# Six chained GpSimd clears behind every four indirect transfers, in a fused mixture-of-experts, attention and feed-forward kernel

## What was changed

A tile `pause` of 128 x 128 float32, which nothing reads, is added, with a semaphore. The helper `rest()` clears it six times on GpSimd; each clear waits until the one before it is done. It is called behind every fourth scatter, behind every group of slot gathers (four transfers, three in the last group of a half), and behind every fourth gather of expert rows. That is 8, 28 and 32 calls, 68 in all, or 408 clears.

```diff
+        pause = sb("pause", [P, P])
...
+        paused = sem("paused")
...
+            rests = 0
+
+            def rest():
+                nonlocal rests
+                for _ in range(6):
+                    if rests:
+                        pool.wait_ge(paused, rests)
+                    g.memset(pause[:], 0.0).then_inc(paused, 1)
+                    rests += 1
+
             def scatter_a(b, lo=0, hi=2 * NT):
...
                     g.indirect_dma_start(xs_a, bass.IndirectOffsetOnAxis(ap=idx_a[:, 1, k, t:t + 1].bitcast(U32), axis=0),
                                          wide[:, i, j, 0:P], None).then_inc(scat, 16)
+                    if jk % 4 == 3:
+                        rest()
...
             def gather_slots(q):
...
+                rest()
 
             def gather(ys, idx, b):
...
+                    if j % 2:
+                        rest()
...
             def gather_b(b, lo=0, hi=2 * NT):
...
+                    if jk % 4 == 3:
+                        rest()
```

## The computation

```python
x = x + moe_a(layernorm(x), ctx)        # 8 experts, top 2, routed by ctx; relu, hidden width 512
x = x + moe_b(layernorm(x))             # 16 experts in 4 groups, 2 groups kept, top 4; silu(w1)*w3, width 128
x = x + attention(layernorm(x), ctx)    # 16 heads of 8, keys and values of ctx, strictly causal mask
x = x + 0.5 * dense(layernorm(x) * gamma + beta)   # dequantised 128 -> 512 -> 128, silu
```

## The kernel as it stood

| | |
|---|---|
| measured time | 844.64 us (843.67 to 845.67) |
| profiled execution, its own time | 853.06 us |
| profiled execution, span | 851.0 us |
| TensorE busy | 753.6 us, 89% of the span |
| VectorE busy | 636.0 us, 75% |
| ScalarE busy | 503.3 us, 59% |
| GpSimd busy | 399.7 us, 47%, in 462 instructions |
| mean granted TensorE clock | 0.951 |
| GpSimd's share of the chain that ended last | 12% |

### Its profile

One profiled execution on the slowest core, in us unless ns is written; L12 is line 12 of the kernel. 1 busy time (PEld: TensorE's weight loads), 2 busy tenths in 40 slices (PEclk: granted clock), 3 DMA queues, 4 the chain that ended last, 5 costly groups with the idle time before them and its releaser, 6 DMA issues.

```text
span 851.0 us, 17576 instructions
## 1 busy us (share of the span) xinstructions
PE 753.6 (89%) x5374; PEld 578.5 (68%) x5374; DVE 636.0 (75%) x1875; ACT 503.3 (59%) x990; POOL 399.7 (47%) x462
## 2 busy tenths in 40 slices
PE   6589999898988896988789999788999998997897
PEld 4467888787877686877678888544555554554675
DVE  5969765575587486769868787678888888894896
ACT  2746666566744555875466776345555555554896
POOL 5356776176002767510267770346775344555000
PEclk9689999999989899999899999989999999999899
DMA  9395688773113229211225220244555454441011
GB/s 308 108 304 186 217 288 256 254 232 88 46 32 96 69 59 365 57 30 46 67 64 155 78 66 26 69 116 119 145 134 141 124 161 125 123 116 40 12 38 50
DMA packets 96496, 106.55 MB, mean 125 GB/s; under 512 B 12724, under 2 KB 70468, under 8 KB 95127
## 3 DMA queue, kind: packets, MB, share of 16 engines
q1 hardware_dynamic: 76856, 78.04, 29.1%
q0 software_dynamic: 8608, 18.22, 8.3%
q10 hardware_dynamic: 10944, 9.18, 3.9%
HBM read 69.21 MB, written 36.18 MB: 124 GB/s over the span
## 4 chain that ended last, share of the span: by engine, by line
PE 43%; DVE 14%; POOL 12%; issue 8%; ACT 4%; DMA 2%; SPq 0%; DVEq 0%; POOLq 0%; ACTq 0%
POOL yg L657 5%; PE y_ps L2165 3%; PE y_ps L2066 3%; PE hid_ps L2051 2%; PE hid_ps L2141 2%; PE hid_ps L2153 2%; PE hid_ps L2142 2%; POOL xr L648 2%; PE tr_ps L2221 2%; PE hid_ps L2035 2%; PE y_ps L1936 2%; DVE negmax L1333 2%; POOL rstd L789 1%; PE y_ps L297 1%; PE hid_ps L2037 1%
## 5 line engine op out<-in xcount | busy, mean ns | idle before, releaser
L648 POOL DMA_INDIRECT xr<-b_tokens,idx_sb x70 | 67.3, 962 | 120.6 <-DVE idx_sb L909 97.8
L1936 PE MATMUL y_ps<-region,hh 128*128 x312 | 85.7, 352 | 9.6 <-DVE hl L1145 9.1
L1333 DVE TENSOR_REDUCE negmax<-hid_ps 128x4 f32<-128x512 f32 x128 | 85.7, 682 | 8.9 <-PE hid_ps L2142 8.5
L1145 DVE TENSOR_TENSOR hl<-hid_ps,hh 128x512 fp32r<-128x512 f32 x78 | 53.8, 689 | 47.6 <-ACT hh L1576 43.1
L657 POOL DMA_INDIRECT yg<-a_rows,idx_a x64 | 61.5, 961 | 39.7 <-issue 39.7
L679 POOL DMA_INDIRECT yg<-b_rows,idx_b x64 | 61.8, 965 | 37.9 <-issue 35.6
L2066 PE MATMUL y_ps<-region,hh 128*128 x280 | 76.3, 349 | 0.1
L2142 PE MATMUL hid_ps<-region 128*128 128x512 f32 x128 | 76.1, 596 | 0.0
L1570 ACT ACTIVATE zb<-hid_ps 128x512 f32<-128x512 f32 x78 | 46.4, 595 | 45.5 <-PE hid_ps L1916 43.7
L1668 ACT ACTIVATE sg<-hid_ps 128x512 f32<-128x512 f32 x70 | 41.8, 597 | 51.4 <-PE hid_ps L2037 49.7
L1936 PEld LDWEIGHTS y_ps<-region,hh 128*128 128x128 f32 x312 | 60.7, 194 | 15.6 <-issue 15.3
(11 more groups left out here) (359 smaller groups left out, 2313.3 us busy)
## 6 DMA issues: line engine op xcount, KB each, us to landing
region<-k_strips SPq DMA_DIRECT2D x128, 64.0 KB
region<-k_strips SPq DMA_DIRECT2D x32, 256.0 KB, 3.0
region<-hl SPq DMA_DIRECT2D x128, 64.0 KB
k_strips<-k_halves SPq DMA_DIRECT2D x24, 256.0 KB
region<-nought SPq DMA_DIRECT2D x6, 1024.0 KB, 13.8
a_rows<-yo SPq DMA_DIRECT2D x20, 256.0 KB, 2.9
b_rows<-yo SPq DMA_DIRECT2D x18, 256.0 KB, 2.1
staged<-a_w_in SPq DMA_DIRECT2D x16, 256.0 KB, 6.2
```

The source lines that it names most:

```text
L648: g.indirect_dma_start(xr[:, q % 3, j * RB:j * RB + w], None, src, bass.IndirectOffsetOnAxis(ap=rows.bitcast(U32), axis=0)).then_inc(x_til ...
L1333: v.tensor_reduce(negmax[:, s % 2, b, :], hid_ps[b % 2][:].rearrange("p (i k) -> p i k", i=HG), AX, ALU.max, negate=True).then_inc(c_max, 1)
L1936: t.matmul(y[:, c0:c0 + 2 * P], hh[:, n % 2, cs], w2a[:, bass.ds(e * (2 * FA) + c * 2 * P, 2 * P)], start=c == 0, stop=False)
```

## Forecast, written ahead of the run

TensorE is busy 89% of the span, but GpSimd's fixed order decides when it gets its next rows in four stretches. The terms, with attention, sum to 53 us, less 3 us for overlap, giving 895 us, range 868 to 925.

## On the chip

The kernel now needs 8.1% more time.

The kernel with the clears takes 915.24 us (910.31 to 917.99, ten runs) against 845.93 us for the kernel before (843.67 to 850.79, ten runs): 69.3 us more, a ratio of 1.0809 with a 95% interval of 1.0781 to 1.0837. The profiled execution took 912.96 us itself, with a span of 910.0 us. The profiled execution of before, at 853.06 us, was slower than all ten timed ones, so the two traces are only 59.0 us apart. Stretches are compared in the traces, and totals by the medians.

The account below looks back on a forecast made before the run.

Parts of the forecast that it names:

- its first term: Layer A's scatters and their landing, ahead of the loads of A's second half: 15 us lost.
- A call costs 1.6 us, 68 calls 110 us: GpSimd, whole kernel: six clears make about 1.6 us per call, 68 calls about 110 us, much of it where GpSimd idles.
- Scatters and their landing, 15 us: Layer A: 12 calls make the scatters land about 19 us later; TensorE has about 5 us in hand; 15 us lost.
- The 24 row gathers behind it, 10 us: From 166 us to the power at 196.23: 24 gathers back to back, with 6 calls, lose 10 us.
- the two terms: Layer A's terms: 15 us for the scatters and their landing, 10 us for the 24 row gathers.
- The gathers of B's first half, 13 us: From 270 us to the landing at 328.22: GpSimd's gathers with 10 calls, less a 3 us wait, lose 13 us.
- The second half of B, 11 us: From 436 to 507 us: 14 calls, 22 us, delay B's last group; TensorE, nearly always busy, loses 11 us.
- Attention, 4 us: Attention's stage: 8 calls delay masks, costing about 4 us.
- Later delays covered by earlier ones, 3 us taken off: Whole path: TensorE's older delays cover some of the later ones, so 3 us come off the 53 us sum.
- The rival that everything falls into slack, 845 us: Whole kernel: GpSimd, idle half the span, runs far enough ahead to absorb every call; 845 us; no-change chance 0.03.
- the rival that the clears harm VectorE: Experiments' rival, any position: clears cost through writes disturbing VectorE or transfers, semaphore steps, code; moved clears stay 890 to 915 us.

## Review

### Why the prediction was right, and where a step of it failed

The forecast was slower, 895 us, in a range of 868 to 925; the time is 915.2 us. The direction and the path (calls in front of transfers that others wait for) held, and the total was 19 us low (50 forecast against 69 measured). That it was not further off is in part luck, as the terms below show: layer A was put too high by 4 us, and inside its first term two wrong figures partly cancelled.

The main cause: every call of six chained clears puts about 1.4 us ahead of all later transfers of GpSimd, and where it issues them back to back these transfers are what the rest of the kernel waits for. What shows it is the kernel with all 408 clears moved to five places where GpSimd waits for other work: 848.3 us, 1.8 us over before, where the changed kernel is 69.3 us over. So GpSimd's 83 us of clears cost next to nothing as work. They cost because of what stands behind them.

Step by step:

- A call costs 1.6 us, 68 calls 110 us: close. The trace has 1.54 us a call, and 1.4 us net, since the gap in front of the next transfer shrinks from 0.30 to 0.17 us. That is some 95 us for 68 calls, of which 69 us reached the end.
- Scatters and their landing, 15 us: from the first scatter to the first gather of A's expert rows the changed kernel took 10.6 us more (13.6 up to the last scatter, less 3.0 behind it). The prediction had the scatters landing 19 us later and TensorE with 5 us of work in hand. The first load of the scattered slots was issued 10.1 us later (149.85 to 159.95), partly because the last scatter landed faster: that load came 5.3 us behind the last scatter before, and 2.7 us after. And TensorE had nothing in hand, as it already waited 0.9 us for that load before the change (waits of TensorE from 83 to 170 us):

```profile
PE tr_ps L1899 <- DMA xr<-a_slots: 0.9, 1, 0.9
```

The prediction also missed that GpSimd gathers the first half's last slot groups between the scatters, so that the calls delay these too. Waits of TensorE from 82 to 180 us after the change (before, its view has no wait for these rows):

```profile
PE tr_ps L1918 <- DMA xr<-a_tokens,idx_sa: 10.3, 2, 6.6
```

So after the change TensorE waited for the slot groups and no longer for the scattered slots. But it began on the scattered slots 10.1 us later (154.17 to 164.30), and their load was issued 10.1 us later too. The two delays are equally long, and no run separates them.

- The 24 row gathers behind it, 10 us: 8.7 us. With layer A's 26 calls alone the kernel took 867.4 us, 20.9 us over before; the two terms had said 25 us.
- The gathers of B's first half, 13 us: 14.3 us in the two traces (9.2 + 5.1), and 15.6 us with those 17 calls alone (862.1 us).
- The second half of B, 11 us: this is the step that failed most clearly. It measured 21.1 us in the traces and 19.6 us with its 17 calls alone (866.1 us). The prediction saw only that the last slot group comes later than TensorE can use it. It missed that the same calls delay the gathers of four blocks of expert rows, which VectorE adds at fixed places between the tiles. VectorE stood there 15.0 us in four waits, and TensorE behind it. With the same calls and the additions at later places those waits fell to 0.4 us, TensorE reached the last slot group 12 us late instead of 20 (in one trace each), and the kernel took 861.3 us, 15.3 us over before. So the part that the prediction saw is worth 12 to 15 us, and the part that it missed 4 to 8 us; the 4 us, which the times give, are not clear of noise.
- Attention, 4 us: 7.6 us between the two traces, 8 to 12 us if the other traces without calls in this stage are taken too, and 13 us as the remainder of the stages that were run alone. No kernel had these 8 calls alone. TensorE's waits for the masked scores, in attention's stage, before:

```profile
PE y_ps L2165 <- POOL zb L771: 3.3, 6, 0.7
```

and after:

```profile
PE y_ps L2184 <- POOL zb L790: 9.5, 9, 2.1
```

- Later delays covered by earlier ones, 3 us taken off: not seen. The stages run one at a time add up to 56.1 us, with 13 us left for attention's calls, and each kept stage is as long alone as in the kernel with all calls (88.5 against 88.2 us for the longest stretch), so no stage hid in another's loss.

The difference of the traces is 59 us and that of the medians 69 us. Of these 10 us, 7 are in the profiled execution of before (853.1 us, against a median of 845.9 us) and 2 in that of after (913.0 against 915.2), and not in the mechanism.

The rival that everything falls into slack, 845 us, would have needed the calls at other places: the slack is real, but it lies in five waits of 10 to 52 us, and most of the calls stood between transfers that follow each other without a wait.

A rule of the Trainium skill bears on the rival that the clears harm VectorE: SBUF — State Buffer, section "SBUF: two separate sides", has GpSimd and VectorE share a pair of ports as an exclusive lock, so that one blocks the other for a whole instruction. It names the VectorE operations that ask for the pair: those in a two-port mode, and those with two inputs in SBUF, the latter only against a GpSimd operation that reads SBUF, which a clear does not. The runs show next to nothing of such blocking here: a clear has a mean of 208 ns in the changed kernel, where a single one of this size took 0.21 us before, VectorE's busy time is 635.9 us against 636.0 us, and 408 moved clears cost 1.8 us.

### What to carry to other kernels

Added work on an engine that is idle half of the time is priced by what its program order puts behind it: look for the rows in which it runs without a gap, and list everybody who waits for those transfers, not only TensorE. An engine with a fixed order that adds late data between its other work (here VectorE) passes every late landing on to its neighbours. When one wait is taken away, check what waits right behind it before its whole length is booked as a gain: here 15 us of waits gave back 8 us in the traces and 4 us in the times, the latter not clear of noise.

### What the runs showed of the hardware that had not been expected

- TensorE's busy time rose from 753.6 to 768.8 us for the same 5374 matmuls. From the first scatter to the last, and from the fourth slot group of layer B's second half to the last, the granted clock averaged 1.00 before and 0.93 and 0.92 after. TensorE had worked almost without a pause there before (60.62 of 60.90 us, 66.10 of 67.50 us) and after the change had waits of up to 6.6 and 4.9 us between its groups. With the calls of one stage at a time the clock was as low in the stretches that had them (0.91 and 0.92), but TensorE's busy time over the whole kernel stayed at 751.4 to 754.2 us. How much of the 69 us this clock made was not separated.
- An indirect gather is not over when GpSimd's row ends. The last one of A's first half, at 143.86 us, has a row of 1.32 us on GpSimd, while the chain counts 8.23 us until TensorE is released:

```profile
143.86 8.23 DMA xr<-a_tokens,idx_sa
152.14 1.11 PE tr_ps L1918 x4
```

The last slot group of B took 4.39 us in the same reading, and a late row gather 2.42 us. The Trainium skill, in Perfetto Trace Analysis, section "DMA Instruction — SWDGE (GPSIMD)", says that such a row ends when the descriptors are generated and not when the data has moved; the trace agrees that the row ends long before the landing, with 1.32 us against 8.23 us. A delay in this stretch (DMA share 0.70) is thus paid on top of a long landing that had been hidden: before the change TensorE had no wait for these rows.
- Six chained clears leave only 0.05 us between them (19.6 us idle over 408), so the chain of waits itself is a small part of a call.
